# A Trainium2 kernel for four attention and expert layers: the first routing by a table of tokens by place and eight indirect reads

## The chip, the cores and the metric

The kernel runs on one core of one Trainium2 chip. A time is the device time of one execution in microseconds (us). Before the change three runs gave 666.95, 668.76 and 668.35 us; the median is 668.35. One further execution was recorded by the hardware profiler: it took 667.85 us, and its trace spans 666.0 us from the first to the last instruction. The engines are TensorE (PE, with its weight loads PEld), VectorE (DVE), ScalarE (ACT), GpSimd (POOL) and SyncE (SP, which issues most transfers).

## What is computed

A residual stream `x` of 4 x 512 tokens with 128 features goes through four layers. Each normalizes `x`, adds an attention over a short context, normalizes again and adds a feed-forward part. The part that matters here is the feed-forward part of the first layer, a routing of each token to one of eight experts with a capacity of 128 tokens per expert:

```python
logits = x @ w_switch + b_switch
routes = softmax(logits).argmax(-1)
oh   = routes[:, None] == arange(E)                    # (2048, 8)
pos  = (cumsum(oh, axis=0) * oh).sum(-1) - 1           # place within the expert
keep = pos < capacity                                  # capacity = 0.5 * 2048 / 8 = 128
slot = where(keep, routes * capacity + pos, E * capacity)
buf_e = zeros(E * capacity + 1, D).at[slot].set(x)[:-1].reshape(E, capacity, D)
h = relu(einsum('ecd,edh->ech', buf_e, w1) + b1)       # 128 -> 512
y = einsum('ech,ehd->ecd', h, w2) + b2                 # 512 -> 128
out = where(keep[:, None], y_flat[slot], x)            # a token over capacity passes through
```

The third layer has a routing of its own (two experts per token, capacity 640, expert 0 computed for all tokens); the second and the fourth layer have other mixtures.

## The kernel before

The 2048 tokens lie in four tiles of 512, each as four chunks of 128 tokens across the 128 partitions. Each engine has a program of its own, written out in order; they meet at semaphores. A layer is a list of stages (`SEQ0` to `SEQ3`), and the function `wavefront` issues them on every engine as a slanted front: in one step tile 3 does a stage, tile 2 the next one, and so on. What stands after a `wavefront` in an engine's program starts when that engine is through with its part of it.

The end of `SEQ0` is the first routing. `scale` writes the normalized tokens, `turn` transposes them, `router` multiplies them with the switch weights, `choose` makes the one-hot row `oh`, `count` (TensorE) makes running sums of `oh` over tokens, and `place` works out a slot for each token. In the form before, `scale` writes rows of 129 numbers into `xs` (128 features and the token's number). GpSimd then sends 16 chunks of 128 tokens into a table in memory that was filled with zeros at the start: `place` of GpSimd calls `send` (L1951), one indirect write each, to the rows named in `to_slot`.

After the wavefront comes `placed("m0", ...)`, the experts. TensorE first folds weights for the next layers (`fold_weights`, L890 to L900, in exchange with VectorE's `fold_weights`, L1615 to L1627), then waits for `sent`, the landing of all 16 writes, and runs `keep_busy` (L920), nine matmuls whose result nobody reads. Meanwhile SP loads the sorted tokens in two groups of four experts. `turn_group` (L989) transposes a group, VectorE copies it out of PSUM (L1667), `hidden` (L1007) and `results` (L1024, L1027) are the two products of an expert, ScalarE applies the ReLU between them (L1288). VectorE copies each result (L1694), GpSimd's `deliver` (L2024) writes it indirectly to the rows of its tokens, SP loads all rows back, and `stats` of `SEQ1` adds them to `x` (L1702).

The chain of waits and the timeline use names of tiles: `tok` is the table of sorted tokens, `res` the table of results, `ps` a PSUM bank, `big` a large work area in SBUF that holds sorted tokens, hidden values and fetched results one after the other.

Of the kernel before, what the change touches and what calls it, by code (L numbers as in the profile page):

```python
# [22 lines left out]
ALU = mybir.AluOpType  # L23
# [8 lines left out]
P = 128  # L32
B = 4
# [45 lines left out]
def banks_used(q):  # L79
# [25 lines left out]
BUSY = 14  # L105
WHOLE_TURN = sum(q[0] == "turn" for q in SEQ0 + SEQ1 + SEQ2) - 1
# [32 lines left out]
CONSTS = [("ident", 128), ("tri", 128), ("ones", 128), ("first", 8), ("base0", 8), ("base2", 8), ("tokid", 16), ("pos", 5), ("chunk", C), ("parity", 2)]  # L139
# [43 lines left out]
def constants():  # L183
# [7 lines left out]
    out[:, slice(*CON_AT["base0"])] = CAP0 * np.arange(E) - 1 - SKIP  # L191
# [24 lines left out]
def build(nc, ins, out):  # L216
    ctx = ExitStack()
    with ctx:
# [3 lines left out]
        def under(name, shape):  # L222

            with nc.sbuf_tensor(name, shape, F32R) as t:
                return t
# [16 lines left out]
        bigR = under("bigR", [P, 4, B, S])  # L242
        big = sb("big", [P, 4, B, S])
# [27 lines left out]
        kvR = under("kvR", [P, B, ATT["L3"]["R"]])  # L271
        kv = sb("kv", [P, NL0 + B * D])
# [58 lines left out]
        first_n = sb("first_n", [P, E])  # L331
        dest_f = sb("dest_f", [P, 2, 5])
# [23 lines left out]

        xg = flat[:, 0:1290].rearrange("p (g n) -> p g n", g=2)
# [6 lines left out]
        tok_d = {"m0": nc.dram_tensor("tok0", (E * CAP0, D + 1), F32, kind="Internal").ap(),  # L364
                 "m2": nc.dram_tensor("tok2", (E * CAP2, D + 1), F32, kind="Internal").ap()}
# [17 lines left out]
        idx_ready, sent = sem("idx_ready"), sem("sent")  # L383
        g_ld = [sem("g_ld0"), sem("g_ld1")]
# [83 lines left out]
        PLACED = {"m0": dict(cap=CAP0, eg=4, ranks=1, whole=0), "m2": dict(cap=CAP2, eg=1, ranks=2, whole=1)}  # L468
# [33 lines left out]
        def _(sp):  # L502
# [11 lines left out]
            for name, a in PLACED.items():  # L514
                nb = E * a["nb"]
                sp.dma_start(tok_d[name].rearrange("(p b) d -> p b d", b=nb), bc(zero[:, :], [P, nb, D + 1], [1])).then_inc(cleared, 16)
# [22 lines left out]

            def placed_traffic(name, k):  # L540

                a = PLACED[name]
                g0 = 0 if name == "m0" else PLACED["m0"]["groups"]

# [13 lines left out]

            for q in range(RING):
                slot_load(q)  # L560
            placed_traffic("m0", 0)
            for q in range(RING, SLOT_BUFS):
                slot_load(q)

# [1559 lines left out]
```

## Time and profile before

| what | value |
|---|---|
| runs, median (range) | 668.35 us (666.95 to 668.76) |
| the profiled execution: time, span | 667.85 us, 666.0 us |
| PE busy, share of the span | 516.6 us, 78% |
| DVE busy | 354.0 us, 53% |
| POOL busy | 254.0 us, 38% |
| ACT busy | 227.1 us, 34% |
| mean granted TensorE clock | 0.833 of full speed |

The shares are averages over stages with different limits. A stage's own limit is read from the chain of waits, which is followed back from the last instruction: at each step it names what released the instruction, or the instruction before it on the same engine. A matmul in fp32 stands in the trace as two records. The granted clock has two levels, 0.50 (1.2 GHz) and 1.00 (2.4 GHz); a value in between is the mean over a stretch in which it changed.

### The profile page before, as it was taken

What the parts mean: (1) busy time and instruction counts of PE and PEld (TensorE: products, weight loads), DVE (VectorE), ACT (ScalarE), POOL (GpSimd) and SP (SyncE); (2) the same over time, 40 slices, a digit from 0 to 9 for tenths busy, and PEclk for the clock granted to TensorE, in tenths of its full rate; (3) what the DMA queues carried; (4) which work ended last, traced back from release to release, by engine and by line L of the source; (5) the groups of instructions that cost most, each with busy time, mean ns of one, the idle gap of its engine ahead of it and who ended that gap; (6) DMA issues with size and microseconds to landing.
All of it is one profiled execution on the core that took longest, in us unless ns stands there. A gap on an engine that the chain in (4) does not pass through costs nothing.

```text
span 666.0 us, 8932 instructions
## 1 busy us (share of the span) xinstructions
PE 516.6 (78%) x3160; PEld 391.8 (59%) x3160; DVE 354.0 (53%) x1149; ACT 227.1 (34%) x435; POOL 254.0 (38%) x367
## 2 busy tenths in 40 slices
PE   4686892549678866596876968997379778999997
PEld 3443482537555541443765947997144375999997
DVE  4579439651198642259877114453575864333334
ACT  3531632103244530051342304442054244444441
POOL 5830768371345201146346771556372060000000
PEclk9688997558875997789565979999769957999999
DMA  8998700001270005850001122211810000000002
GB/s 289 307 163 167 255 1 0 13 19 39 74 251 0 1 0 162 222 186 0 1 0 41 53 71 64 74 41 34 222 32 0 1 1 0 1 1 1 1 0 64
DMA packets 63292, 47.56 MB, mean 71 GB/s; under 512 B 6313, under 2 KB 55109, under 8 KB 63120
## 3 DMA queue, kind: packets, MB, share of 16 engines
q1 hardware_dynamic: 59904, 41.55, 23.5%
q0 software_dynamic: 2912, 4.87, 2.3%
q10 hardware_dynamic: 432, 0.57, 0.3%
q8 instruction: 25, 0.41, 0.3%
q14 instruction: 19, 0.16, 0.1%
HBM read 34.75 MB, written 13.35 MB: 72 GB/s over the span
## 4 chain that ended last, share of the span: by engine, by line
PE 55%; DVE 20%; POOL 10%; issue 7%; DMA 4%; ACT 2%; SPq 1%; POOLq 0%; ACTq 0%; DVEq 0%
PE ps L1062 9%; PE ps L1024 6%; POOL tok L1951 5%; DVE st L1380 4%; PE ps L924 3%; PE ps L926 3%; PE ps L925 3%; DVE rz L1467 3%; PE ps L610 3%; PE ps L622 3%; PE ps L721 3%; PE ps L664 2%; PE ps L787 2%; PE ps L654 2%; DVE x L1702 2%
## 5 line engine op out<-in xcount | busy, mean ns | idle before, releaser
L1719 DVE SCALAR_TENSOR_TENSOR x<-ps,gate,x 128x128 f32<-128x128 f32 x128 | 36.0, 344 | 62.8 <-PE ps L1062 62.8
L1062 PEld LDWEIGHTS ps<-moe_w,big 128*128 128x128 f32 x512 | 63.2, 196 | 4.1 <-issue 1.7
L1303 ACT ACTIVATE big<-ps,col 128x512 f32<-128x512 f32 x64 | 44.0, 688 | 58.8 <-PE ps L926 58.4
L1062 PE MATMUL ps<-moe_w,big 128*128 128x128 f32 x512 | 63.6, 280 | 0.2 <-DVE x L1710 0.2
L2024 POOL DMA_INDIRECT res<-qT,dest x43 | 42.0, 976 | 55.2 <-DVE qT L1694 47.9
L1951 POOL DMA_INDIRECT tok<-r,to_slot x48 | 48.0, 1001 | 31.9 <-DVE to_slot L1541 18.5
L1863 POOL TENSOR_SCALAR rstd<-mv 128x4 f32<-128x4 f32 x44 | 10.6, 240 | 123.1 <-DVE mv L1383 122.0
L1238 ACT ACTIVATE xn<-x,negmean,rstd 128x128 f32<-128x128 f32 x48 | 21.0, 485 | 91.0 <-POOL negmean L1868 91.0
L610 PE MATMUL ps<-con,xn 128*128 128x128 f32 x128 | 30.6, 385 | 27.5 <-DVE xn L1396 21.1
L1866 POOL TENSOR_TENSOR rstd<-rstd,half 128x4 f32<-128x4 f32 x44 | 46.0, 1046 | 0.0
L1467 DVE RECIPROCAL rz<-ps 128x512 f32<-128x512 f32 x12 | 40.1, 3345 | 9.6 <-PE ps L740 9.4
L610 PEld LDWEIGHTS ps<-con,xn 128*128 128x128 f32 x128 | 21.0, 198 | 39.1 <-DVE xn L1396 38.8
L1024 PE MATMUL ps<-moe_w,big 128*128 128x128 f32 x344 | 40.8, 275 | 0.0
L1288 ACT ACTIVATE big<-ps 128x320 f32<-128x320 f32 x56 | 23.7, 440 | 48.0 <-PE ps L926 47.8
L1024 PEld LDWEIGHTS ps<-moe_w,big 128*128 128x128 f32 x344 | 39.6, 192 | 0.1
L920 PE MATMUL ps<-tri,ones 128*128 128x512 bf16 x46 | 17.6, 559 | 27.7 <-DMA big<-res 16.9
L1694 DVE COPY qT<-ps 128x128 f32<-128x128 f32 x43 | 12.5, 292 | 45.8 <-PE ps L1024 29.4
L926 PE MATMUL ps<-qTR,moe_r 128*128 128x512 f32 x80 | 32.6, 408 | 0.0
L640 PE MATMUL ps<-sq,xT 128*128 128x128 f32 x128 | 20.5, 313 | 15.4 <-DVE xT L1469 15.4
L640 PEld LDWEIGHTS ps<-sq,xT 128*128 128x128 f32 x128 | 17.8, 217 | 23.7 <-DVE xT L1469 22.0
L1380 DVE BATCH_NORM_STATS2 st<-x 128x6 f32<-128x128 f32 x128 | 27.9, 280 | 5.8 <-DMA x<-in_x 4.9
L924 PE MATMUL ps<-qTR,moe_r 128*128 128x512 f32 x64 | 28.8, 450 | 2.0 <-DVE oh L1529 2.0
(297 smaller groups left out, 1179.0 us busy)
## 6 DMA issues: line engine op xcount, KB each, us to landing
ring<-in_ew SPq DMA_DIRECT2D x21, 256.0 KB, 5.1
moe_w<-in_m0w SPq DMA_DIRECT2D x16, 256.0 KB, 6.3
moe_w<-in_m2w SPq DMA_DIRECT2D x16, 256.0 KB, 5.2
big<-res SPq DMA_DIRECT2D x12, 256.0 KB, 4.4
moe_w<-in_ew SPq DMA_DIRECT2D x11, 256.0 KB, 5.4
tok<-zero SPq DMA_DIRECT2D x1, 2580.0 KB, 28.9
ring<-in_ewg SPq DMA_DIRECT2D x9, 256.0 KB, 4.8
big<-tok SPq DMA_DIRECT2D x7, 322.5 KB, 3.4
```

The source lines that it names most:

```text
L610: last = nc.tensor.transpose(ps[2 * t][:, cols(c)], from_, ident)
L640: last = mm(ps[2 * t + 1][:, cols(c)], xT[0:width, t, cols(c)], w, start=True, stop=True)
L924: mm(o, high, x_high_, start=True, stop=False)
L926: mm(o, low, x_high_, start=False, stop=True).then_inc(h_mm, 1)
L1024: last = mm(o, hid[:, i % 2, f, cols(b)], moe_w[:, e, 512 + P * f:512 + P * f + P], start=f == 0, stop=f == 3 and bias is None)
L1062: last = mm(ps[7 - i % 2][:, cols(c)], big[:, f, i % B, cols(c)], w[:, e, F + P * f:F + P * f + P], start=f == 0, stop=f == FC - 1)
L1303: A(big[:, f, i % B, :], ps[(i * FC + f) % 6][:, :], fn, bias=V(bias, e * FC + f)).then_inc(h_act, 1)
L1380: i = v.bn_stats(st[:, C * t + c, :], d[:, C * t + c, :])
L1467: link(v.reciprocal(rz[:, :], ps[2 * t + 1][:, :]))
L1866: g_.tensor_tensor(rstd[:, tt], rstd[:, tt], half[:, :], ALU.pow).then_inc(rstd_ready[t], 1)
L1951: g_.indirect_dma_start(out=tok_d[name], out_offset=bass.IndirectOffsetOnAxis(ap=to_slot[:, j:j + 1], axis=0), in_=xs[:, j % (B * C), :], ...
L2024: g_.indirect_dma_start(out=res_d[name], out_offset=bass.IndirectOffsetOnAxis(ap=dest[:, at:at + 1], axis=0), in_=ysb[:, i % 2, cols(b)], ...
```

## The change

The first routing takes another form; the other layers stay.

The tokens are written once, in their own order, to a table `row0` in memory (SP, `rows_away`), as soon as `scale` has made them. `place` on VectorE gives each token its place within its expert (`rank`) and a one-hot row over 128 places (`rank_hot`). GpSimd's new `choose` stage multiplies `oh` with the pair (partition, chunk number + 1) of each token (`named`). TensorE's new stage `invert` multiplies `rank_hot` with `named` and sums over all 16 chunks: the result has a row for each place and two columns for each expert, the partition and the chunk of the token that has this place. From it VectorE's `rows_of` makes `rows_at`, the row to read, and `dest`, the row to write. GpSimd's `gather` issues eight indirect reads, one for each expert, straight into the work area. The 16 indirect writes, the zeroed table they went to, and SP's two loads of sorted tokens are gone.

Around it: the experts are turned in four groups of two (`eg=2`) and each group waits for its own two reads; `keep_busy` ahead of them and the wait for 16 writes are gone; the folding of weights is cut in two, keys before the experts and values behind them; VectorE's additions of tokens over capacity move in between the experts, and its preparation of masks moves behind them; ScalarE's wait for the next tile's variance, which the shared space of `xs` asked for, goes.

```diff
-        ("stats", "out", "r"), ("scale", "x3"), ("gain",), ("stats", "x3", "x"), ("scale", "xs"),
-        ("turn", "xs", D, None, None), ("router", "wr0"),
-        ("choose", "m0"), ("count", "m0"), ("place", "m0")]
+        ("stats", "out", "r"), ("scale", "x3"), ("gain",), ("stats", "x3", "x"), ("scale", "xn"),
+        ("turn", "xn", D, None, None), ("router", "wr0"),
+        ("choose", "m0"), ("count", "m0"), ("place", "m0"), ("invert",)]
...
-        PLACED = {"m0": dict(cap=CAP0, eg=4, ranks=1, whole=0), "m2": dict(cap=CAP2, eg=1, ranks=2, whole=1)}
+        PLACED = {"m0": dict(cap=CAP0, eg=2, ranks=1, whole=0), "m2": dict(cap=CAP2, eg=1, ranks=2, whole=1)}
...
+            def rows_away():
+
+                for t in range(B):
+                    sp.wait_ge(tok_ready, 4 * ROW_TURN + t + 1)
+                    sp.wait_ge(tok_act, 4 * ROW_SCALE + t + 1)
+                    sp.dma_start(row_d[t * S:(t + 1) * S, :].rearrange("(c p) d -> p c d", p=P), xn[:, C * t:C * t + C, :]).then_inc(rows_out, 16)
...
+            def invert():
+
+                def stage(t):
+                    pe.wait_ge(idx_ready, t + 1)
+                    pe.wait_ge(named_ready, t + 1)
+                    for c in range(C * t, C * t + C):
+                        last = mm(ps[1][:, 0:2 * E], rank_hot[:, c, :], named[:, c, :, :].rearrange("p a b -> p (a b)"),
+                                  start=c == 0, stop=c == B * C - 1)
+                    if t == B - 1:
+                        last.then_inc(inv_mm, 1)
+                return stage
...
-                pe.wait_ge(idx_ready, B if name == "m0" else 2 * B + 1)
+                    pe.wait_ge(idx_ready, 2 * B + 1)
                 if name == "m0":
 
                     mm(ps[2][:, 0:SLOTS], W("Dq"), V("sqT", 0, SLOTS), start=True, stop=True).then_inc(dq_mm, 1)
-                    pe.wait_ge(qblk_ready, 1)
                     fold_weights()
...
-                pe.wait_ge(sent, 16 * (B * C if name == "m0" else 3 * B * C))
-                keep_busy(ps[7], BUSY // 2 + 2)
+                if name == "m2":
+                    pe.wait_ge(sent, SENT)
+                    keep_busy(ps[7], BUSY // 2 + 2)
...
+                    else:
+                        pe.wait_ge(r_ld[g], 16 * gb)
...
                 def stage(t):
                     act.wait_ge(nm_ready, 4 * k + t + 1)
-                    if norm == NORM_X3 + 1 and t < B - 1:
-                        act.wait_ge(var_ready[t + 1], norm)
...
+                    if t == 0:
+                        v.tensor_copy(ranks, ps[0][:, cols(1)])
+                    link(v.tensor_tensor(gt[:, chunks(t), :], counted, oh[:, chunks(t), :], ALU.mult))
+                    link(v.tensor_reduce(rank[:, chunks(t)], gt[:, chunks(t), :], AX.X, ALU.add))
+                    v.tensor_tensor(rank_hot[:, chunks(t), :], bc(ranks, [P, C, P], [1]), bc(rank[:, chunks(t)], [P, C, P], [2]),
+                                    ALU.is_equal).then_inc(idx_ready, 1)
+                return stage
+
+            def rows_of():
+
+                dve.wait_ge(inv_mm, 1)
+                link(v.tensor_copy(found, ps[1][:, 0:2 * E]))
+                link(v.scalar_tensor_tensor(out=found[:, 0:E], in0=found[:, E:], scalar=float(P), in1=found[:, 0:E], op0=ALU.mult, op1=ALU.add))
+                v.tensor_scalar(rows_at[:, :], found[:, 0:E], -float(P), 0.0, ALU.add, ALU.max).then_inc(rows_ready, 1)
...
+                    if name == "m0":
+                        for c in range(2 * i_, 2 * i_ + 2):
+                            i = v.scalar_tensor_tensor(out=x[:, c, :], in0=xn[:, c, :], scalar=drop[:, c:c + 1], in1=x[:, c, :],
+                                                       op0=ALU.mult, op1=ALU.add)
+                        link(i)
...
-            fold_weights()
+            rows_of()
+            fold_keys()
+            slot_queries()
+            v.tensor_scalar(drop[:, :], rank[:, :], float(CAP0), None, ALU.is_gt)
+            v.tensor_scalar(wgt[:, 0:nb], rank[:, :], float(CAP0), None, ALU.is_le)
+            folded_keys()
             evacuate("m0", 0)
-
-            dve.wait_ge(sent, 16 * nb)
+            folded_values()
+            set_masks()
+            dve.wait_ge(rows_out, 16 * B)
             wavefront(make, SEQ1)
...
+            def gather():
+
+                pool.wait_ge(rows_ready, 1)
+                pool.wait_ge(rows_out, 16 * B)
+                for e in range(E):
+                    g_.indirect_dma_start(out=xg0[:, e, :], out_offset=None, in_=row_d,
+                                          in_offset=bass.IndirectOffsetOnAxis(ap=rows_at[:, e:e + 1], axis=0), bounds_check=B * S - 1,
+                                          oob_is_err=False).then_inc(r_ld[e // 2], 16)
```

How the instructions stand now is shown at three places. A name before the arrow is what an instruction writes, names behind it what it reads, and the numbers are the shape of what is written; x16 says that sixteen such instructions follow each other.

GpSimd, between the last normalization of `SEQ0` and the first of `SEQ1`, before:

```order
L1868 TENSOR_TENSOR negmean<-negmean,rstd 128x4
L1951 DMA tok<-r,to_slot 1024x129 x16
L2024 DMA res<-qT,dest 2048x128 x8
L1863 TENSOR_SCALAR rstd<-mv 128x4
L1864 TENSOR_SCALAR negmean<-mv 128x4
```

and after:

```order
L1944 TENSOR_TENSOR negmean<-negmean,rstd 128x4
L2030 TENSOR_TENSOR table<-oh,con 128x64 x4
L2040 DMA big<-row,rows_at 128x128 x8
L2124 DMA res<-qT,dest 2048x128 x8
L1939 TENSOR_SCALAR rstd<-mv 128x4
```

Sixteen indirect writes have become four small products (`named`) and eight indirect reads; the eight writes of results stay.

TensorE, from the last running sum to the first result of an expert, before:

```order
L844 MATMUL ps<-oh,ones 128x8
L969 MATMUL ps<-col,sq 128x16
L890 MATMUL ps<-col,sq 128x128 x2
L890 MATMUL ps<-col,sq 64x128 x2
L894 MATMUL ps<-xT,sq 128x128
L895 MATMUL ps<-xT,sq 128x128
L896 MATMUL ps<-xT,sq 128x128
L898 MATMUL ps<-sq,rep 128x128 x4
L900 MATMUL ps<-wout,vr 128x128 x4
L920 MATMUL ps<-tri,ones 128x512 x9
L989 MATMUL ps<-con,big 128x128 x8
L1007 MATMUL ps<-big,moe_w 128x128 x8
```

and after:

```order
L880 MATMUL ps<-table,rank_hot 128x16 x12
L1008 MATMUL ps<-col,sq 128x16
L927 MATMUL ps<-col,sq 128x128 x2
L927 MATMUL ps<-col,sq 64x128 x2
L931 MATMUL ps<-xT,sq 128x128
L932 MATMUL ps<-xT,sq 128x128
L933 MATMUL ps<-xT,sq 128x128
L1030 MATMUL ps<-con,big 128x128 x2
L1052 MATMUL ps<-big,moe_w 128x128 x4
L1030 MATMUL ps<-con,big 128x128 x2
L1052 MATMUL ps<-big,moe_w 128x128 x4
L1030 MATMUL ps<-con,big 128x128 x2
```

The inversion (`rank_hot`) stands ahead of the folding, the value products and the nine matmuls of `keep_busy` no longer stand ahead of the experts, and two transposes stand ahead of each of the first groups instead of eight at once.

VectorE, from the last `place` on, before:

```order
L1541 TENSOR_SCALAR to_slot<-slot 128x4
L1725 TENSOR_REDUCE have<-gb 128x16
L1727 TENSOR_SCALAR drop<-have 128x16
L1728 COPY wgt<-have 128x16
L1730 SCALAR_TENSOR_TENSOR x<-r,drop,x 128x128 x16
L1735 TENSOR_SCALAR dqT<-ps,col 128x16
L1736 TENSOR_TENSOR qblk<-dqT,con 128x256
L1742 TENSOR_SCALAR madd_t<-mask_tok 128x4x64 x2
```

and after:

```order
L1610 TENSOR_TENSOR rank_hot<-table,rank 128x512
L1617 COPY gt<-ps 128x16
L1618 SCALAR_TENSOR_TENSOR gt<-gt 128x8
L1619 TENSOR_SCALAR rows_at<-gt 128x8
L1620 TENSOR_SCALAR gt<-gt 128x8
L1621 SCALAR_TENSOR_TENSOR dest<-gt 128x8
L1681 COPY xT<-ps 128x128
L1682 COPY xT<-ps 64x128
L1684 TENSOR_TENSOR rep<-ps,con 128x4x64 x2
L1686 COPY vr<-ps 64x512
```

The five operations that make row numbers follow the last equality at once, `fold_keys` stands right behind them, and the sixteen additions and the masks have left this place.

## Rows read from the trace of the kernel before

**Rows 1.** Chain of waits, 104 to 196 us: start, length (us), what, line.

```profile
127.05 0.18 DVE to_slot L1541
...
128.19 0.31 POOL tok L1951
...
147.87 2.08 DMA tok<-r,to_slot
...
150.08 4.00 PE ps L920 x9
...
176.80 2.27 DMA res<-qT,dest
...
182.07 1.15 DVE x L1702 x4
```

**Rows 2.** Lines L1951 and L2024: duration (min/median/max, ns), landing from issue.

```profile
L1951 POOL DMA_INDIRECT tok<-r,to_slot x48: 969/972/1463, 128.2 to 392.7; - x48
...
DMA to landing us min/median/max: 2.1/2.3/3.6
...
DMA to landing us min/median/max: 2.1/2.2/4.7
```

**Rows 3.** Timeline of VectorE, 114 to 130 us: start, length, engine, line, operation.

```profile
114.99 0.72 DVE L1374 TENSOR_TENSOR x<-x,xn 128x512 f32<-128x512 f32 x1
...
126.29 0.18 DVE L1534 SCALAR_TENSOR_TENSOR gb<-ps,oh 128x32 f32<-128x32 f32 x1
...
127.13 0.18 DVE L1525 TENSOR_REDUCE gm<-lg 128x4 f32<-128x32 f32 x1
...
128.12 0.18 DVE L1534 SCALAR_TENSOR_TENSOR gb<-ps,oh 128x32 f32<-128x32 f32 x1
...
128.96 0.18 DVE L1534 SCALAR_TENSOR_TENSOR gb<-ps,oh 128x32 f32<-128x32 f32 x1
```

**Rows 4.** Timeline of TensorE's slot query and weight folding, 130 to 146 us.

```profile
130.82 0.61 PE L969 MATMUL ps<-col,sq 128*128 128x16 f32 x2 [1.97 <-DVE to_slot L1541]
...
136.55 2.27 PE L890 MATMUL ps<-col,sq 128*128 128x128 f32 x8 [5.12 <-DVE qblk L1736]
...
141.79 2.07 PE L898 MATMUL ps<-sq,rep 128*128 128x128 f32 x8
```

**Rows 5.** Busy time by engine: masks, fold_keys, key copies, value copies (VectorE third).

```profile
136.41:137.45 1.04, 0.90 (x4) 0.91 (x4) 0.99 (x7) 0.00 (x0) 0.93 (x1) 0.50 0.14 44
138.85:140.62 1.77, 0.00 (x0) 0.00 (x0) 1.74 (x5) 0.00 (x0) 1.39 (x2) 0.50 0.11 33
145.91:146.53 0.62, 0.00 (x0) 0.00 (x0) 0.62 (x4) 0.00 (x0) 0.37 (x1) 0.50 0.00 0
146.53:148.55 2.02, 0.00 (x0) 0.00 (x0) 1.98 (x4) 0.00 (x0) 1.66 (x2) 0.50 0.03 4
```

**Rows 6.** The same view: length, PE, PEld, DVE, ACT, POOL, PEclk, DMA, GB/s.

```profile
141.80:145.80 4.00, 4.00 (x17) 3.55 (x16) 0.00 (x0) 0.00 (x0) 3.09 (x4) 0.50 0.05 9
66.00:70.00 4.00, 3.19 (x12) 2.50 (x12) 3.86 (x18) 0.08 (x1) 1.67 (x4) 0.53 0.60 164
316.00:320.00 4.00, 3.19 (x12) 2.50 (x12) 3.86 (x17) 0.14 (x1) 1.67 (x4) 0.50 0.00 0
152.00:156.00 4.00, 3.05 (x10) 1.47 (x9) 0.77 (x2) 0.00 (x0) 0.00 (x0) 0.61 0.28 82
156.00:176.00 20.00, 19.63 (x148) 17.59 (x147) 3.07 (x10) 9.04 (x32) 6.53 (x7) 1.00 0.06 19
```

**Rows 7.** Timeline of the first routing's experts, 148 to 176 us.

```profile
155.88 0.63 PE L989 MATMUL ps<-con,big 128*128 128x128 f32 x4 [0.95 <-DVE dest L1671]
...
156.35 2.11 PE L1007 MATMUL ps<-big,moe_w 128*128 128x128 f32 x16
...
159.69 1.16 PE L1007 MATMUL ps<-big,moe_w 128*128 128x128 f32 x8
...
175.74 0.29 DVE L1694 COPY qT<-ps 128x128 f32<-128x128 f32 x1 [1.21 <-PE ps L1027]
```

More of the change, by code:

```diff
@@ L105 @@
 BUSY = 14
+SENT = 16 * (2 * B * C + 2)
+ROW_TURN = sum(q[0] == "turn" for q in SEQ0) - 1
+ROW_SCALE = sum(q[0] == "scale" for q in SEQ0) - 1
 WHOLE_TURN = sum(q[0] == "turn" for q in SEQ0 + SEQ1 + SEQ2) - 1
@@ L271, in build @@
         kvR = under("kvR", [P, B, ATT["L3"]["R"]])
+        table = under("table", [P, 2 * B * C * E + P], BF16)
+        named = table[:, 0:2 * B * C * E].rearrange("p (c j e) -> p c j e", c=B * C, j=2)
+        ranks = table[:, 2 * B * C * E:]
         kv = sb("kv", [P, NL0 + B * D])
@@ L331, in build @@
         first_n = sb("first_n", [P, E])
+        rows_at = sb("rows_at", [P, E], U32)
+        rank = sb("rank", [P, B * C])
         dest_f = sb("dest_f", [P, 2, 5])
@@ L839, in stage @@
                     pe.wait_ge(oh_ready, 4 * k + t + 1)
+                    if name == "m0" and t == 0:
+                        mm(ps[0][:, cols(1)], ones[:, :], tri[:, :], start=True, stop=True)
                     o = ps[2 * t][:, 0:C * E]
@@ L983, in turn_group @@
                 def turn_group(g):
-                    done = sum(1 for q in range(g + 1) if q % 2 == g % 2) + sum(1 for q in range(g0) if q % 2 == g % 2)
-                    pe.wait_ge(g_ld[g % 2], 16 * done)
+                    if name == "m2":
+                        pe.wait_ge(g_ld[g % 2], 16 * (g // 2 + 1))
+                    else:
+                        pe.wait_ge(r_ld[g], 16 * gb)
                     if g >= 1:
@@ L1947, in router, with choose, stage @@
                 return stage
+            def choose(name):
+                def stage(t):
+                    pool.wait_ge(oh_ready, t + 1)
+                    tt = slice(C * t, C * t + C)
+                    g_.tensor_tensor(named[:, tt, :, :], bc(oh[:, tt, :], [P, C, 2, E], [2]),
+                                     bc(K("pair")[:, 2 * C * t:2 * C * t + 2 * C].rearrange("p (c j) -> p c j", j=2), [P, C, 2, E], [3]),
+                                     ALU.mult).then_inc(named_ready, 1)
+                return stage if name == "m0" else None
+            def gather():
[5 more added lines that the diff above has]
+                                          oob_is_err=False).then_inc(r_ld[e // 2], 16)
+                pool.wait_ge(rows_ready, 2)
+                pool.wait_ge(cleared, 48)
             def send(name, j):
@@ L2013, in keys @@
                 return stage
-            make = dict(keys=keys, heads=heads, project=project, gain=gain, place=place, stats=stats, scale=scale, turn=turn, up=up, maxima=maxima, router=router)
+            make = dict(keys=keys, heads=heads, project=project, gain=gain, choose=choose, place=place, stats=stats, scale=scale, turn=turn, up=up, maxima=maxima, router=router)
             def deliver(name, seen):
@@ L2035, in _ @@
             wavefront(make, SEQ0)
+            gather()
             deliver("m0", 0)
```

118 lines of the change are left out of this document (69 added, 49 removed).

## The prediction

> **What bounds the kernel now.** I read the page first: TensorE is the busiest engine, but its row of slices and its granted clock are low in the eighth and ninth slice (116 to 150 us), while GpSimd is busy there. The chain of waits over 104 to 196 us says why [rows 1]. When VectorE has named the first slots (to_slot at 127.05, 0.17 us long), GpSimd starts 16 scatters one after the other, from 128.19 to the last at 147.87: 19.68 us for 15 intervals, 1.31 each. The last lands 2.08 later, and only then do TensorE (`keep_busy`, 4.00 us at 150.08) and the load of the sorted tokens go on. The expert stage follows, and its end too is on the chain: the last store of results starts at 176.80, and VectorE picks up the first tokens at 182.07. The reader should see that 128 to 156 holds almost no arithmetic: it is a serial list of GpSimd instructions, their landing, and a load. One scatter is 0.97 us of GpSimd, at most 1.46, and lands 2.3 us (2.1 to 3.6) after its start [rows 2]. From 156 to 176 TensorE is busy 19.63 of 20 us at a granted clock of 1.00, which is 2.4 GHz (0.50 is 1.2) [rows 6]: that stage is bound by TensorE itself.
>
> **The change part by part.** All times are on the clock of the profile of before.
>
> *End of the routing on VectorE.* `place` of tile 0 starts at 126.29; `choose` of tile 3 lies between 127.13 and 128.12 (five small operations, 0.99, so 0.20 each); one old `place` takes 0.84 (128.12 to 128.96) [rows 3]. The new one is a product and a sum (0.40) and an equality over 128x512. That form isn't in the trace: it can't be cheaper than a small operation (0.20) and should not be dearer than the 128x512 addition in fp32, 0.72 [rows 3], which has as many elements; I take 0.72. So 1.12 a tile, 0.2 more for copying the ranks in tile 0: 126.29 + 1.32 = 127.6, `choose` 128.6, three more tiles 132.0. The copies of token numbers that go, and the product over pairs that GpSimd now does ahead of this, lie beside TensorE's router work: nothing.
>
> *The inversion.* The last four 16-wide matmuls wait for the last equality. Bounds: nothing, and the 0.61 of the slot query matmul; I take 0.3: 132.3. Three small VectorE operations give rows_at at 132.9.
>
> *Eight gathers for sixteen scatters.* GpSimd's first scatter started 0.97 us after to_slot was written (127.22 to 128.19) [rows 1]. With the same lead the first gather starts at 133.9, the others 1.31 apart. No indirect read is in the trace. From below its landing is bounded by the scatter's 2.1, from above by the longest landing of a result store, 4.7 [rows 2]; a gather has the same 128 pieces of some 512 bytes, so I take 2.2. Pairs of experts are complete at 137.4, 140.0, 142.6 and 145.3. The 1 MB of rows is written from 113 on behind nothing that still has to be issued, and is long down by 133; with 4.7 a store too.
>
> *TensorE and VectorE until the first expert.* The folding of weights now stands between the inversion and the first group, the value half moved behind the experts. TensorE: slot query 0.61 and four products 2.27 [rows 4]: 135.2. VectorE's `fold_keys`: 1.77 [rows 5]: 136.95. Three products, from 140.62 to the start of the next line at 141.79 in the old trace [rows 4, 5]: 138.1. Beside them VectorE has 1.1 us for the slot queries and two masks, four small operations. Then two transposes, 0.55 (four took 0.63 at full clock [rows 7]), and VectorE's key copies, 0.62 [rows 5], and the group's own copy, 0.4, run to 139.2. Half a microsecond for the hops between engines: the first expert starts at **139.7**, against 156.35 [rows 7]. That is 16.65 us earlier. The gathered pair (137.4) is ready 0.7 before TensorE asks for it (138.1), so a later gather costs nothing up to there. VectorE copies while the gathers are issued, and the scatters show 0.97 to 1.46 us [rows 2]: two gathers at 1.46 would be 1.0 late, 0.3 on the path. I keep 0.97, the median's price, and 655.4. The Trainium skill (DMA: Bandwidth & Descriptors, section "SWDGE vs HWDGE vs iDMA") says that the rings into which GpSimd writes its descriptors lie in SBUF, in the state from which VectorE locks GpSimd out in its two-port mode; by that rule gathers beside VectorE's copies stand at the dear end, and the sum is 655.7. The trace shows the spread and not its cause.
>
> *The expert stage.* From the first hidden product (156.35) to the copy of the last result (175.74) it took 19.39 us [rows 7]. The eight experts stay the same. Added: transposes of four small groups in between instead of two large ones ahead, 0.55 + 0.32 + 0.32 = 1.2. Removed: `keep_busy`. Its matmuls had brought the clock up: half (0.50) until about 155.1, where the mean of 152 to 156 is 0.61 [rows 6], thus 5.0 us after they began. Now the experts themselves begin at half clock. Two bounds: a burst of 128-wide work at 66 to 70 us had the clock up after 3.8 us (0.53 over 4 us), the same code at 316 to 320 had not (0.50), and 4 us of solid folding products at 141.8 to 145.8 left it at 0.50 [rows 6]. I take 5 us at half speed, which loses 2.5; ends 1.9 and 4. So the last copy comes at 139.7 + 19.39 + 1.2 + 2.5 = 162.8, 12.95 earlier.
>
> *The tail.* From 175.74 to 182.07 (6.33) nothing changes. What was put into it: TensorE folds the values (two runs like the 2.07 at half clock [rows 4], about 1.1 each at full: until 164.9), VectorE follows with 2.02 and the masks with 1.04 [rows 5]: 168.0. The fetched tokens come at 169.1. These edits cost nothing while that 1.1 us of cover holds. VectorE's 16 additions of dropped tokens fit between experts, where it was busy 3.07 us of 20 [rows 6]. The weight loads of the next stage are queued behind the same result loads on SP and move along.
>
> **Sum.** -16.65 + 1.2 + 2.5 = -12.95. The profiled execution took 667.85 (span 666.0), so 654.9; the median of the runs, 668.35, gives **655.4 us**.
>
> **Rivals.**
>
> *TensorE stays at half clock.* This ends on the other side. Without a warm-up, and with a wait for data between groups, the clock might never rise in the experts. For it speaks the folding at 0.50 [rows 6]; against it that nothing here makes TensorE wait once two pairs are there (the last pair lands at 145.3, and is asked for at some 149, after four hidden blocks and two results), and the rise at 69.8. Price: eight matmul records take 1.16 at full and 2.07 at half clock [rows 4, 7], a factor 1.8: 19.39 becomes 34.9 (+15.5), transposes +1.0, and the value folding, now 4.1 us, outlasts its cover by 0.9. From 652.9 (the sum without the 2.5) that makes 670.3. It turns into a loss when the clock eats over 15.4 us, so only if it stays low to the end. The Trainium skill (TensorE: Matmul & The Clock Gate, section "HAM oscillation — how this bites in real kernels") describes this: short bursts between waits for data fall back to the low clock each time; by that rule the time is 670.3, and the folding at 0.50 agrees with it, the rise at 69.8 does not.
>
> Its chance is 4%: the experts are one unbroken run of some 20 us, longer than any run in the trace that stayed at 0.50 with matmuls 128 wide.
>
> *Gathers twice as dear.* If a read needs two descriptors' worth of GpSimd (1.94 + 0.34 apart, landing 3.2), the first pair comes at 139.4, 1.3 late on the path, the last at 153.1, where TensorE waits 2.4: 659.1. For it: no such row exists. Against: same count and size. 13%.
>
> *The gain comes back later.* The clock's rise falls differently for the same code at 66 and at 316 us [rows 6], and all later stages move by 13 us, so it may fall better or worse there: 2 us either way, inside the range. A transfer tied to absolute time would hold the next stage, but none is under way by 160. Nothing gained at all, 668: 3%.
>
> **How the numbers follow.** Forecast 70% (651 to 659), dear gathers 13% (657 to 662), clock up late, after 8 us or more, 6% (657 to 664), half clock throughout 4%, no gain 3%, more than 17 us gained 4%. The range 650.5 to 662 leaves out 13%: its lower end is the sum without clock loss (652.9) and 2.4 us of luck with the later clock, its upper end dear gathers and a late clock together. A measurement of this kernel tells 0.3% (2 us) from no change. Faster 0.92, same 0.04, slower 0.04.
>
> **What would show it.** Last equality near 132; first gather near 134, interval 1.3; first hidden product at 139 to 141; granted clock 0.5 until about 145, then 1.0; last result copy near 163; VectorE's masks done ahead of the load of results; first fetched tokens near 169. I am wrong if gathers are over 2 us apart, if the clock stays at 0.5 through the experts, or if VectorE is late in the tail.

## The result and the profile after

The changed kernel takes 658.74 us (median of nine runs, 653.23 to 660.80), the kernel before 669.12 us beside it (median of ten runs, one of which took 1384.07). The ratio is 0.983, with a 95% interval from 0.9797 to 0.9862: 9.2 to 13.6 us faster, 11.4 in the middle. The forecast was 655.4 us, a gain of 12.95; the range of 650.5 to 662 holds the result. The profiled execution took 656.49 us (span 654.7, mean granted clock 0.828).

The chain of waits after, through the routing and the first experts, has these pieces (start, length, what). It answers to [rows 1]:

```profile
131.23 0.70 DVE rank_hot L1610
131.98 0.29 PE ps L880 x4
132.70 0.18 DVE rows_at L1619
133.78 0.31 POOL big L2040
135.37 2.52 DMA big<-row,rows_at
138.02 0.68 PE ps L1030 x2
139.20 2.08 PE ps L1052 x8
141.70 1.71 PE ps L1052 x8
143.82 0.89 PE ps L1069 x8
159.85 0.30 DVE qT L1787
162.41 2.26 DMA res<-qT,dest
164.74 2.87 DMA big<-res
167.73 1.15 DVE x L1795 x4
```

The 20 us of scatters, their landing and `keep_busy` are gone from it. The start of the first gather and the landing of the second (L2040) are left before the first transposes (L1030), and the first hidden product (L1052) starts at 139.20. The first fetched tokens come at 167.73, where they came at 182.07 [rows 1]: **14.34 us of local gain**.

GpSimd's timeline (start, length, engine, line, operation, tile out<-in, idle before) shows the price of a gather, which answers to [rows 2]:

```profile
133.78 1.29 POOL L2040 DMA_INDIRECT big<-row,rows_at  x1 [4.62 <-DVE dest L1621]
135.37 0.99 POOL L2040 DMA_INDIRECT big<-row,rows_at  x1 [0.30 <-issue]
```

The other six look like the last row. The view of this line adds that a gather lands 2.5 to 3.0 us after its start.

The windows of the same stretch (busy time of PE, PEld, DVE, ACT, POOL, then the granted clock, DMA share and GB/s) answer to [rows 6]:

```profile
132.00:138.00 6.00, 4.00 (x20) 3.09 (x21) 3.35 (x15) 0.00 (x0) 3.31 (x4) 0.50 0.08 23
138.00:142.00 4.00, 3.46 (x15) 3.08 (x16) 1.24 (x5) 1.48 (x4) 3.09 (x4) 0.50 0.19 49
142.00:146.00 4.00, 4.00 (x27) 3.66 (x27) 1.45 (x6) 1.83 (x6) 1.86 (x2) 0.80 0.20 49
146.00:160.00 14.00, 14.00 (x107) 12.55 (x107) 4.92 (x19) 6.49 (x24) 5.91 (x6) 1.00 0.07 23
```

The experts begin at 0.50; 0.80 as the mean of 142 to 146 puts the rise at 143.6, 4.4 us after their start. From the first hidden product to the end of the last result copy it took 22.44 us (139.20 to 161.64), and 19.68 before (156.35 to 176.03).

Of the 14.34 us, 11.36 are left at the end of the two profiled executions (667.85 to 656.49). Where the other 3 us went is seen by setting the starts of the same instructions in the profiles beside each other. One later part matters for this, the slot stage. The second layer's feed-forward part averages the tokens of each tile into 16 slots (`daverage`), runs small experts on the slots with weights that SP loads meanwhile, and ends in the keys and values that the tokens' queries read. The columns are stretches, in us: A from the first choice of the routing to the first fetched tokens, B from there to the first product of the queries behind the slots of the second layer, C from there to the second routing's fetched tokens, D from there to the end of the span.

| profile | start to A | A | B | C | D |
|---|---|---|---|---|---|
| before | 121.02 | 61.05 | 99.95 | 191.29 | 192.7 |
| after | 121.09 | 46.64 | **104.03** | 190.25 | 192.7 |

C and D differ by 1.04 and nothing; B lost 4.08. Most of this loss is TensorE's clock. These are windows at like distances from the last tile of `daverage` (first row to last: 0 to 6, 6 to 24, 24 to 32, 32 to 40 us behind its start), first of before, then of after:

```profile
246.10:252.10 6.00, 4.13 (x20) 3.18 (x18) 2.89 (x8) 1.88 (x2) 0.00 (x0) 1.00 0.00 0
252.10:270.10 18.00, 11.32 (x73) 3.32 (x77) 4.42 (x14) 1.23 (x2) 2.67 (x3) 0.74 0.75 210
270.10:278.10 8.00, 5.83 (x128) 4.60 (x128) 0.30 (x2) 0.00 (x0) 0.00 (x0) 0.72 0.77 189
278.10:286.10 8.00, 5.75 (x18) 3.12 (x19) 1.48 (x4) 2.61 (x4) 4.57 (x7) 0.71 0.92 268
```

```profile
231.50:237.50 6.00, 5.33 (x18) 4.05 (x16) 1.85 (x5) 1.88 (x2) 0.00 (x0) 0.72 0.00 0
237.50:255.50 18.00, 10.27 (x71) 3.01 (x71) 5.37 (x17) 1.23 (x2) 2.67 (x3) 0.81 0.70 190
255.50:263.50 8.00, 5.27 (x96) 3.83 (x96) 0.09 (x1) 0.00 (x0) 0.00 (x0) 0.55 0.98 233
263.50:271.50 8.00, 4.89 (x43) 3.77 (x43) 1.62 (x5) 0.00 (x0) 2.59 (x5) 0.50 0.46 130
```

The code is the same and the amount of work too. In before the clock was full while the last tile was averaged and in part of the last two windows; after, it was low in part of the first window (0.72) and low in the last two. TensorE's timeline shows what that cost at two places, the averaging of the last tile and products that follow the last slot expert (before, then after):

```profile
246.13 3.62 PE L827 MATMUL ps<-big,r 128*128 128x256 f32 x16
280.08 1.11 PE L880 MATMUL ps<-sq,rep 128*128 128x128 f32 x8
```

```profile
231.52 5.31 PE L849 MATMUL ps<-big,r 128*128 128x256 f32 x16
268.91 2.02 PE L917 MATMUL ps<-sq,rep 128*128 128x128 f32 x8
```

The averaging of the last tile lost 1.69 us (mean clock 0.68 against 1.00). From the first product with the last slot weights to the end of B it took 7.53 us against 5.41, 2.12 lost (0.50 against 0.94). Between the two lies a part whose chain of waits ends in the issue and the landing of the slot weights: 21.44 us against 20.90, 0.54 lost. The work ahead of the last tile took 0.27 less.

### The profile page after: what moved, and what is told of

It reads as the page before. It is cut to its first block, busy times and chain, and to the rows that moved or that the text cites. A ratio compares the mean times of both kernels' runs of the same rounds, so it can differ in the third digit from the quotient of the medians.

```text
span 654.7 us, 8941 instructions
## 1 busy us (share of the span) xinstructions
PE 520.1 (79%) x3168; PEld 396.6 (61%) x3168; DVE 354.1 (54%) x1142; ACT 227.9 (35%) x435; POOL 246.5 (38%) x363
## 4 chain that ended last, share of the span: by engine, by line
PE 57%; DVE 21%; POOL 8%; issue 6%; DMA 5%; ACT 2%; SPq 1%; POOLq 0%; ACTq 0%; DVEq 0%
PE ps L1112 9%; PE ps L1069 6%; DVE st L1428 4%; POOL tok L2048 4%; PE ps L963 3%; PE ps L964 3%; PE ps L965 3%; DVE rz L1515 3%; PE ps L632 3%; PE ps L644 3%; PE ps L743 3%; PE ps L676 2%; PE ps L686 2%; PE ps L809 2%; DVE x L1795 2%
## 5 line engine op out<-in xcount | busy, mean ns | idle before, releaser
L632 PE MATMUL ps<-con,xn 128*128 128x128 f32 x144 | 35.8, 397 | 37.9 <-DVE xn L1444 32.1
L1286 ACT ACTIVATE xn<-x,negmean,rstd 128x128 f32<-128x128 f32 x56 | 24.6, 485 | 99.6 <-POOL negmean L1944 99.6
L632 PEld LDWEIGHTS ps<-con,xn 128*128 128x128 f32 x144 | 24.8, 205 | 50.7 <-DVE xn L1444 49.8
L2048 POOL DMA_INDIRECT tok<-r,to_slot x32 | 31.4, 980 | 18.1 <-DVE to_slot L1589 9.3
L959 PE MATMUL ps<-tri,ones 128*128 128x512 bf16 x37 | 14.9, 585 | 19.6 <-DMA big<-res 14.9
```

The source lines that it names most:

```text
L632: last = nc.tensor.transpose(ps[2 * t][:, cols(c)], from_, ident)
L2048: g_.indirect_dma_start(out=tok_d[name], out_offset=bass.IndirectOffsetOnAxis(ap=to_slot[:, j:j + 1], axis=0), in_=xs[:, j % (B * C), :], ...
```

## The experiments

The theory was: the scatters leave the path and the half clock of the experts takes back some 2.5 us. Against it stood two rivals, that gathers bind behind the first pair, and for the 3 us lost later, that the slot weights' transfers end stretch B at their own pace rather than the clock. In the code below `...` stands for lines left out, `keep_busy(bank, n)` issues n matmuls whose result nobody reads, and `link` makes the engine wait for the end of the instruction in it. The stretches of all profiles stand here (E is from the first hidden product to the end of the last result copy):

| profile | start to A | A | E | B | C | D |
|---|---|---|---|---|---|---|
| e1 fold filled | 122.31 | 46.47 | 22.49 | 100.07 | 191.28 | 192.6 |
| e2 gathers apart | 119.97 | 58.86 | 32.28 | 101.82 | 190.87 | 193.2 |
| e3 slots filled | 122.85 | 46.68 | 22.31 | 101.14 | 192.04 | 193.4 |
| e4 before, slots filled | 122.44 | 60.85 | 19.68 | 99.06 | 190.44 | 193.2 |
| e5 values ahead | 119.97 | 52.70 | 22.49 | 100.88 | 191.57 | 193.3 |
| e6 before, no keep_busy | 121.60 | 62.83 | 21.89 | 103.13 | 191.67 | 193.0 |
| e7 filled, new order | 120.39 | 44.86 | 20.90 | 100.74 | 190.87 | 193.3 |
| e8 e7 and slots filled | 120.16 | 44.81 | 20.84 | 99.65 | 189.80 | 193.1 |
| e9 2 us later | 121.84 | 49.48 | 23.11 | 99.28 | 191.52 | 193.6 |
| e10 4 us later | 120.57 | 51.09 | 22.68 | 99.41 | 190.95 | 193.3 |

**e1: the clock up before the first expert**

```diff
                 last.then_inc(f_mm, 1)
+                keep_busy(ps[7], 4)
                 pe.wait_ge(f_sb, 1)
```

> Four more 512-wide matmuls that nobody reads stand in TensorE's wait for VectorE during the folding of keys (132.5 to 136.6 us in the profile after), so that the clock should be up before the first expert at 139.2. Theory 'the half clock costs the experts 2.3 us': the third pair is reached 2 us sooner, the last result copy comes at 157.9 instead of 159.85, and the time is 2 us below that of the changed kernel. Rival 'the gathers bind there': the third pair of gathered tokens lands at 143.1 (139.27 + 1.30 + 2.55) and was asked for at 143.2, so TensorE waits for it in the place of running slowly; the last result copy stays within 0.5 us of 159.85 and the time within 0.5 us of the changed kernel.

Measured: 656.94 us median (654.54 to 663.03), ratio 0.9815 (0.9776 to 0.9854). The clock was full when the experts began, and E did not move (22.49 against 22.44). TensorE's timeline says why (the bracket: idle before, and what ended it):

```profile
139.27 0.41 PE L1031 MATMUL ps<-con,big 128*128 128x128 f32 x2 [0.57 <-DMA big<-row,rows_at]
140.20 1.16 PE L1053 MATMUL ps<-big,moe_w 128*128 128x128 f32 x8 [0.52 <-DVE big L1759]
141.83 0.44 PE L1031 MATMUL ps<-con,big 128*128 128x128 f32 x2 [0.47 <-DMA big<-row,rows_at]
142.10 1.06 PE L1053 MATMUL ps<-big,moe_w 128*128 128x128 f32 x8
144.43 0.44 PE L1031 MATMUL ps<-con,big 128*128 128x128 f32 x2 [1.27 <-DMA big<-row,rows_at]
```

An expert's product now takes 1.16 in place of 2.08, and the time saved is spent waiting for the landing of each of the first three pairs (0.57, 0.47 and 1.27 us, the last two inside E). The theory that removing the half clock would give back 2.3 us falls; the gathers bind underneath it.

**e2: gathers further apart**

```diff
+                    link(g_.tensor_tensor(named, bc(oh[:, 0:B * C, :], [P, B * C, 2, E], [2]), ..., ALU.mult))
                     g_.indirect_dma_start(out=xg0[:, e, :], ...)
```

> GpSimd repeats a small product ahead of each of the eight gathers, which should put them some 2.2 us apart instead of 1.30. Theory 'every pair up to the third is on the path' (slack in the profile after 0.1, 0.5, 0.1 and 2.6 us): the third pair lands 5.4 us later (six products of 0.9), at 148.5, and the last result copy comes 5 us later, near 165; time +5 us against the changed kernel, with less to gain back from the clock, which is up by then. Rival 'only the first pair counts': it lands 1.8 us later, and the last result copy comes 1.7 us later.

Measured: 668.62 us (665.31 to 671.12), ratio 0.9972 (0.9946 to 0.9998). The gathers came 2.47 us apart (2.75 for the first two), and A grew by 12.2 us, over twice what either theory said. TensorE's timeline and the windows:

```profile
138.93 0.66 PE L1030 MATMUL ps<-con,big 128*128 128x128 f32 x2 [2.22 <-DMA big<-row,rows_at]
143.68 0.69 PE L1030 MATMUL ps<-con,big 128*128 128x128 f32 x2 [1.49 <-DMA big<-row,rows_at]
148.57 0.69 PE L1030 MATMUL ps<-con,big 128*128 128x128 f32 x2 [2.50 <-DMA big<-row,rows_at]
160.82 1.16 PE L1052 MATMUL ps<-big,moe_w 128*128 128x128 f32 x8
```

```profile
140.00:160.00 20.00, 15.90 (x66) 14.38 (x66) 3.26 (x11) 5.90 (x16) 10.05 (x12) 0.50 0.10 26
160.00:164.00 4.00, 4.00 (x29) 3.44 (x28) 1.72 (x7) 1.35 (x5) 0.98 (x1) 0.92 0.05 16
```

The three waits are 6.2 us together, where the changed kernel had 0.19. That is half of the 12.2. The other half fits the clock: it stayed at half until about 160, not 143.6, so that the 15.90 us of matmuls from 140 to 160 ran at half speed, the full-length products at 2.08 each. Why it stayed so long is not shown by the waits alone: the last of them ended at 148.57, and behind it TensorE worked without a break for 12.1 us before the clock rose (0.67 as the mean of 160 to 161). The Trainium skill (TensorE: Matmul & The Clock Gate, section "HAM oscillation — how this bites in real kernels") describes bursts between waits for data that start cold each time; the 0.50 between the waits agrees with it, the 12.1 us at 0.50 behind them do not. The changed kernel without the waits does not fall under it.

**e3 and e4: matmuls put into the waits of the slot stage, in both forms**

```diff
                     last.then_inc(da_mm, 1)
+                    keep_busy(ps[2 * t + 1], 2)
...
+                keep_busy(ps[7], 7)
                 pe.wait_ge(slot_rows, 1)
...
+                keep_busy(ps[7], 10)
                 pe.wait_ge(slot_rows, 3)
...
                 for k in range(QK):
+                    keep_busy(ps[7], 2)
```

and two each ahead of the waits for `slot_rows` 5 and 6.

> The changed kernel with matmuls that nobody reads in TensorE's waits of the slot stage (two behind each daverage tile, seven and ten in the waits for VectorE, two ahead of each step of the second slot product, two and two behind it). Stretch looked at: first fetched tokens to the first product of the queries behind the slots, 104.03 us in the profile after and 99.95 in the profile before. Theory 'the 3 us are given back because the clock falls in that stretch': with the clock held up it is at most 100 us, the same within 1 us as in e4, and this kernel is some 14 us faster than e4 and 3 to 5 us faster than the changed kernel. Rival 'the weights' transfers end the stretch at their own pace': it stays 2 to 4 us longer than in e4, and this kernel is only 11 us faster than e4.

> The kernel before with the same matmuls in the same waits. Theory 'clock': the stretch from the first fetched tokens to the first product of the queries behind the slots, 99.95 us in the profile before, comes to 98 to 100 us, as in e3, and the time to 0 to 2 us below that of the kernel before. Rival 'transfers': 100 us here against 103 to 104 in e3.

Measured: e3 655.16 us (653.61 to 657.89), ratio 0.9759 (0.9734 to 0.9783); e4 666.64 us (665.35 to 669.70), ratio 0.994 (0.9918 to 0.9961). Both gain some 4 us over their own form by the medians, and e3 is 11.5 us faster than e4, not the 14 that the theory of the clock asked for. B is 101.14 in e3 and 99.06 in e4, longer in e3 as the rival said, but only in part by the rival's mechanism. Of the 2.08 between them 0.59 lie in the part that waits for the slot weights (20.79 and 20.20 us), and 1.35 behind the last weights (6.76 and 5.41). There, between 24 and 40 us behind the last averaging tile (two windows of 8 us each, e3, then e4), it is again the clock that differs.

```profile
259.40:267.40 8.00, 5.27 (x74) 2.29 (x72) 0.80 (x3) 0.00 (x0) 0.61 (x1) 0.83 0.46 118
267.40:275.40 8.00, 7.17 (x18) 4.23 (x18) 1.41 (x3) 3.27 (x5) 3.96 (x6) 0.53 1.05 301
```

```profile
273.00:281.00 8.00, 5.25 (x80) 2.97 (x79) 1.09 (x4) 0.00 (x0) 0.63 (x2) 1.00 0.51 138
281.00:289.00 8.00, 5.69 (x23) 2.83 (x22) 2.67 (x4) 5.15 (x8) 3.94 (x6) 1.00 1.04 295
```

So the added matmuls did not hold the clock to the end of e3's slot stage, and the pair does not test the theory as it was meant to.

**e5: the folding of values and the masks back ahead of the experts**

```diff
                     fold_weights()
+                    fold_values()
...
-                if name == "m0":
-                    fold_values()
...
             folded_keys()
+            folded_values()
+            set_masks()
             evacuate("m0", 0)
-            folded_values()
-            set_masks()
```

> The changed kernel with the value half of the folding and the masks put back ahead of the experts, on TensorE and VectorE. Theory 'the cut of the folding carries its own part of the gain, because nothing hides it there once the scatters are gone': eight products at half clock on TensorE (4.1 us) and VectorE's value copies and masks (2.02 + 1.04 us) stand ahead of the first group's copy, less what the clock gains by rising earlier; the first expert starts 5 to 6.5 us later than 139.2, the first fetched tokens come 3 to 6 us later, time +3 to +6 us. Rival 'the gathers hide it too': TensorE and VectorE wait for gathers anyway, and the first fetched tokens come less than 2 us later.

Measured: 663.92 us (659.63 to 666.13), ratio 0.991 (0.9874 to 0.9946); A is 6.06 longer. VectorE's timeline shows the line of work that the first group's copy (L1757) now stands behind:

```profile
140.76 0.69 DVE L1697 COPY vf_L<-ps 128x512 f32<-128x512 f32 x1 [3.32 <-PE ps L940]
141.37 1.40 DVE L1699 TENSOR_SCALAR vf_L<-ps,con 128x512 f32<-128x512 f32 x2
142.69 0.67 DVE L1714 TENSOR_SCALAR madd_t<-mask_tok 128x256 f32<-128x256 uint8 x2
143.68 0.41 DVE L1757 COPY big<-ps 128x256 f32<-128x256 f32 x1
```

So the cut of the folding, together with the moved masks, carries 6 of the 14.3 us. Undone, about half of the change's gain goes with it, although in the kernel before this work lay beside the scatters and ended (148.51) before the last of them had landed (149.95).

**e6: the kernel before without its warm-up**

```diff
-                keep_busy(ps[7], BUSY // 2 + 2)
+                if name == "m2":
+                    keep_busy(ps[7], BUSY // 2 + 2)
```

> The kernel before without its nine matmuls that nobody reads ahead of the first routing's experts; all tokens are there, so that no gather can bind. Theory 'what the half clock costs the experts by itself': the first expert starts some 2.4 us earlier (tokens landed near 152.3 in place of TensorE free at 154.1), the clock rises 4 to 5 us into the experts, which loses 2 to 2.5 us; the last result copy stays within 1 us of 176.03, time the same. Rival 'without a warm-up the clock does not rise among the experts': the last result copy comes more than 5 us later and the time rises by as much.

Measured: 669.64 us (668.14 to 674.04), ratio 0.9996 (0.9974 to 1.0018). E grew by 2.21, which is the price of a cold start where no gather can bind. Measured from the first choice, the first expert came 0.5 us earlier and not 2.4: the transposes waited for the load of sorted tokens until 153.47, 31.87 behind the first choice (153.88 and 32.86 in before). `keep_busy` had lain beside that load. The 1.8 us that A lost in the profile are more than the times show, whose interval reaches to 1.2 us slower than before.

**e7: e1, and the third pair turned behind the first results**

```diff
-                    if i % eg == eg - 1 and g + 2 < a["groups"]:
+                    if name == "m2" and i % eg == eg - 1 and g + 2 < a["groups"]:
                         turn_group(g + 2)
...
                     results(i, units)
+                    if name == "m0" and (i + 1) % eg == eg - 1 and (i + 1) // eg + 2 < a["groups"]:
+                        turn_group((i + 1) // eg + 2)
```

> e1 with one more edit: TensorE turns the third and the fourth pair behind the results of the expert before, not ahead of them. In e1 it waited 1.27 us at the third pair while the results of the first expert could have run. Theory 'gathers bind up to the third pair, and the half clock is the next limit behind them': from the first hidden product to the last result copy 21.0 us, where the changed kernel took 22.44 and e1 22.49; the time 1 to 1.5 us below that of e1. Rival 'ScalarE or VectorE takes the place of the gathers': 22 us or more, time as e1.

Measured: 657.12 us (651.99 to 658.49), ratio 0.9813 (0.9778 to 0.9849). E is 20.90, 1.6 less than in e1, as the theory had it, and 1.2 above the 19.68 of before, which is what the prediction put down for turning four groups among the experts. TensorE's timeline no longer shows a wait at the third pair:

```profile
141.06 1.06 PE L1070 MATMUL ps<-moe_w,big 128*128 128x128 f32 x8
142.04 0.48 PE L1073 MATMUL ps<-b2m,con 8*128 8x128 f32 x2
142.48 0.44 PE L1031 MATMUL ps<-con,big 128*128 128x128 f32 x2
142.76 1.06 PE L1053 MATMUL ps<-big,moe_w 128*128 128x128 f32 x8
```

The medians of e1 and e7 do not show the 1.6 us: they differ by less than the spread of either.

**e8: e7 and the filled slot stage**, the edits of both.

> e7 and the matmuls of e3 in the waits of the slot stage together. If both gains are separate: 1 to 1.5 us below e3's 655.2, so 653 to 654 us (ratio to the kernel before 0.973 to 0.975). If the clock in the slot stage falls by chance whatever is put there: between 652 and 658, with the stretch from the last averaging tile to the first product of the queries anywhere from 33 to 38 us (40.2 in the profile after, 36.1 in e1, 38.5 in e2, 35.3 in e3, 33.3 in e4).

Measured: **652.3 us** (649.35 to 653.86), ratio 0.9754 (0.9724 to 0.9784), the fastest here by median; its ratio is not told apart from that of e3. From 24 us behind the last averaging tile to the end of B the clock was full.

**e9 and e10: everything behind the routing later**

```diff
                 dve.wait_ge(inv_mm, 1)
+                for _ in range(10):
+                    link(v.tensor_copy(found, ps[1][:, 0:2 * E]))
```

with 20 copies in e10.

> The changed kernel with ten small copies on VectorE (0.21 us each when linked) ahead of the list of rows, so that gathers, experts and all later stages come 2.1 us later with nothing else changed. Theory 'fixed prices': from the first choice to the first fetched tokens 48.7 us (46.64 in the profile after), time +2.1 us, near 660.5. Theory 'where a stage lies in time decides how the clock falls in later ones': the same 48.7 us locally, but the stretch from the first fetched tokens to the first product of the queries (104.0, 100.1, 101.8, 100.9, 100.7 in the profiles of the changed form so far; 100.0 and 103.1 in the form before) and the time move by some other amount, up to 4 us either way.

> The same with twenty copies, 4.2 us. 'Fixed prices': 50.8 us from the first choice to the first fetched tokens, time +4.2 us, near 662.7, twice the loss of ten copies. 'Position decides the clock': the loss against the changed kernel is not in proportion to the delay, and may be less with twenty than with ten.

Measured: e9 657.67 us (655.63 to 659.73), ratio 0.9833 (0.98 to 0.9866); e10 658.17 us (657.05 to 664.34), ratio 0.9858 (0.9817 to 0.9899). A grew by 2.84 and 4.45 us, and the medians stayed where the changed kernel was. In the profiles B is 99.3 and 99.4 against 104.03, so that a kernel made 2.84 us slower in A left the slot stage earlier than the changed one did. The windows of e9 from the last averaging tile on show the clock of before again, not that of after:

```profile
235.50:241.50 6.00, 4.09 (x20) 3.13 (x18) 2.93 (x8) 1.88 (x2) 0.00 (x0) 1.00 0.01 2
241.50:259.50 18.00, 11.35 (x73) 3.34 (x77) 4.39 (x14) 1.23 (x2) 2.67 (x3) 0.75 0.83 216
259.50:267.50 8.00, 6.35 (x129) 5.28 (x129) 0.71 (x3) 0.00 (x0) 0.00 (x0) 0.72 0.77 176
267.50:275.50 8.00, 6.18 (x18) 2.83 (x18) 1.76 (x4) 3.51 (x6) 4.57 (x7) 0.79 1.00 305
```

Against fixed prices (0.983 + 2.84/669 = 0.987, and 0.990) e9's interval ends just below and e10's just above, and the 0.983 has an interval of its own: the times lean to the theory of position and do not prove it.

All twelve profiles together show what varies in B. The last averaging tile took 3.62 us at a clock of 1.00 in before, e1, e9 and e10, and 5.13 to 5.31 at 0.68 to 0.70 in after, e2, e5, e6 and e7. From the last slot weights to the end of B it took 5.4 us in nine profiles, 7.5 in after, 6.7 in e3 and 6.5 in e2 (0.50, 0.56 and 0.70). The part that waits for the slot weights took 20.1 to 21.4 us in all twelve, with no order by the clock (0.70 in e9 and 20.11, 0.92 in e8 and 21.30). The profile after has both slow places; of the others only e2 has both, the second in part.

## Why the forecast came close, and which of its steps failed

- **Routing and inversion: right.** The last equality ended at 131.92 (forecast 132.0; each took 0.69, the bound taken was 0.72), the first gather started at 133.78 (133.9), the interval was 1.30 (1.31), but 1.59 behind the first.
- **Landing of a gather: too low.** 2.5 to 3.0 us, not 2.2. With that and the longer first interval the first pair landed at 137.89 (137.4) and was not ready "0.7 before TensorE asks for it": TensorE waited 0.19 us for it. The first expert still came at 139.20 (139.7): the folding's products ended at 137.83 (138.1), and from there it took 1.37 (1.6).
- **"Nothing here makes TensorE wait once two pairs are there": wrong, and hidden by a second miss.** At half clock the experts took just as long as the gathers needed. e1 shows the waits at full clock, and in e7 the longest of them, at the third pair, is gone by order. The 2.5 us put down for the half clock are right as a price by itself (e6: 2.21), but in this kernel they lay on the gathers' pace and removing them alone gave nothing. The term of 1.2 for four groups fits e7 (20.90 against 19.68), whose order of groups is another.
- **Expert stage and tail: a little better than forecast.** Last result copy at 161.35 (162.8), tail 6.38 (6.33), masks done at 166.23 and fetched tokens at 167.73 (cover of 1.5; forecast 1.1). Locally -14.34, where -12.95 was forecast. That the moved folding and masks matter once their cover is gone is shown by e5.
- **"All later stages move by 13 us", at no cost of their own: this is the step that failed.** 3 us of the local gain were missing at the end of the profiled pair: 4.08 lost in stretch B, 1.04 regained in C. The timed runs agree that some is missing, as their 9.2 to 13.6 lie below the local 14.3. The prediction had "the gain comes back later" as a rival at 2 us either way, by the clock or by a transfer tied to absolute time. In the profiles it is the clock: 3.81 of the 4.08 are slower products at two places, and 0.54 the wait for the slot weights, less the 0.27 saved ahead of them. e9 excludes a transfer tied to absolute time: with everything later it reached the end of B at 270.60, ahead of the changed kernel's 271.76. Why the clock was lower there is not shown. Local over-gain (1.4) and later loss (3) partly cancelled, and that the total came out this close is luck.
- **The rival "gathers twice as dear" was priced far too low.** It had 659.1; e2, with gathers 2.47 apart, took 668.6. The prediction kept it apart from "TensorE stays at half clock". In e2 they come together: twelve runs with the waits took 665.31 to 671.12, all longer than any of the changed kernel's, and half of the loss is the clock, which stayed down through the waits and for 12.1 us behind them.
- **GpSimd beside VectorE.** The sum that the rule of the Trainium skill would have given (DMA: Bandwidth & Descriptors, section "SWDGE vs HWDGE vs iDMA") was 655.7, with gathers at the dear end. Seven of eight gathers took 0.99 to 1.00 us, whether VectorE was at work beside them, mostly copying out of PSUM, or not; the first took 1.29 in every profile with gathers, also with VectorE idle for most of it. So the gathers here show no such loss. The trace of before does, at a place that the prediction did not look at: one scatter of the first routing, at 136.13, took 1.21 beside VectorE's masks (137.54 and 1.21 in e4, 136.70 and 1.21 in e6), and three of the mask operations took 0.39, 0.32 and 0.32 us there, 0.16, 0.14 and 0.21 behind the experts in the changed kernel. That agrees with a lock between the two engines, at some 0.2 us; no run isolates it.

**What stays open.** B in the profiles of the changed form whose slot stage was left alone is 104.0, 100.1, 101.8, 100.9, 100.7, 99.3 and 99.4, on average 100.9; in the two of the form before 99.95 and 103.1, on average 101.5. So a loss of 4 us in B is not a property of the change; it belongs to this pair of executions. Yet the timed runs say 11.4 (9.2 to 13.6), and stretch A is 14.2 to 14.6 shorter in every pair (before with after, before with e1, e4 with e3). Time at half clock, 2 x (1 - mean clock) x span, was on average 233 us in the 51 runs of before beside the experiments and 225 in 11 of after, 8 less, while A alone saves 14 in the profiles (36.6 to 22.4, from its clock of 0.70 and 0.76). So some 6 us more at half clock must lie in other stages of the typical run. The profiled execution of before, at 222, was itself better than its average; that of after, at 225, was typical. Among the changed kernel's own runs, 208 us at half clock goes with 653.2 and 654.6 us and 228 to 232 with 657.7 to 660.8, about 0.23 us for each; 6 us are then an estimated 1.4 of the 3 missing. Where they lie in the runs without a profile can't be seen, and the rest is within the interval.

## What to carry to other kernels

When a serial list leaves the path, look at what it covered: here the folding of weights had lain hidden beside the scatters, and moving it and the masks was 6 of the 14 us. Price a wait for data on TensorE twice, once as the wait and once as a clock that may stay down with it; with gathers 2.47 us apart the second was, by difference, as large as the first. And where the mean clock varies from run to run, judge an edit of a few us by its own stretch in the trace and by many runs, since a later stage can give back or add nearly 4 us by the clock alone.

## What the runs showed of the hardware

- A gather of 128 rows of 512 bytes costs GpSimd much the same as a scatter, 0.99 to 1.00 us (1.29 for the first of a series) and 0.30 to the next, and lands in 2.5 to 3.0 us (median 2.6), 0.3 later than the scatter's median of 2.3 [rows 2].
- The same code at the same distance from the same instruction ran at different clocks in different executions: 8 us at 0.72 in e9 and at 0.55 in the profile after. The Trainium skill (TensorE: Matmul & The Clock Gate, section "Part 1: The HAM clock gate (the "warmup" mystery)") says that the window by which activity is judged runs free and does not restart with the kernel, so that the rise varies from run to run; the last averaging tile, at 0.68 in after and 1.00 in e1, e9 and e10, agrees with that, though these differ also in what came before.
- In e2 TensorE worked without a break from 148.57 to 160.67, 12.1 us of products at 0.50, before the clock rose; in the profile after it rose 4.4 us behind the start of the experts.
- One scatter beside VectorE's masks took 1.21 us in before, e4 and e6, where its neighbours took 0.97; gathers beside copies out of PSUM stayed at 0.99 to 1.00.
- In the slot stage the part that waits for the weights took 20.1 to 21.4 us in all profiles, at mean clocks from 0.70 to 0.92.
- Matmuls whose result nobody reads, put into waits, were worth some 4 us of the whole time when put into the slot stage of either form (e3, e4), and nothing that E shows where a transfer bound underneath (e1, 22.49 against 22.44).
